# Scores of the next group issued ahead of values and rotated values; on ScalarE the exponential ahead of a copy

**Profile.** How to read it: one execution, slowest core, us unless ns; L and a number is a source line. 1 busy time by engine, 2 the same in 40 slices (tenths; PEclk the granted TensorE clock), 3 DMA queues, 4 the chain that set the end, 5 groups by cost and what they waited for, 6 DMA issues and landing times.

```text
span 737.5 us, 12274 instructions
## 1 busy us (share of the span) xinstructions
PE 700.7 (95%) x4074; PEld 557.2 (76%) x4074; DVE 523.7 (71%) x850; ACT 406.5 (55%) x748; POOL 95.2 (13%) x88
## 2 busy tenths in 40 slices
PE   8999999999999999998999999999898989999993
PEld 6788887888888888777667678867766647888883
DVE  5657779667746676666887676676688978677766
ACT  5343233323346667756776676765676764554552
POOL 2000000047000900000000000000004001303703
PEclk9999999999999999999999999999999999999998
DMA  7547552355455766667898766656788633533451
GB/s 256 194 171 250 206 182 79 105 178 180 162 185 179 250 195 206 190 214 226 270 361 268 232 223 220 227 186 223 229 279 293 205 100 129 169 130 129 154 173 59
DMA packets 70679, 145.07 MB, mean 197 GB/s; under 512 B 7920, under 2 KB 8192, under 8 KB 69984
## 3 DMA queue, kind: packets, MB, share of 16 engines
q1 hardware_dynamic: 69200, 137.26, 56.5%
q0 software_dynamic: 1200, 6.70, 2.4%
q10 hardware_dynamic: 224, 0.39, 0.2%
HBM read 142.23 MB, written 2.10 MB: 196 GB/s over the span
## 4 chain that ended last, share of the span: by engine, by line
PE 87%; DVE 5%; issue 3%; DMA 2%; ACT 1%; POOL 1%; SPq 0%; ACTq 0%; DVEq 0%; POOLq 0%
PE bank L585 37%; PE acc L585 16%; PE acc L897 8%; PE bank L797 8%; PE bank L877 8%; PE bank L762 7%; DMA a_raw<-a 1%; PE bank L775 1%; PE bank L828 1%; DMA b_raw<-b 1%; PE bank L619 1%; DVE score L1644 1%; POOL resid L558 1%; DVE b_lo L1382 1%; DVE score L1652 0%
## 5 line engine op out<-in xcount | busy, mean ns | idle before, releaser
L1382 DVE TENSOR_TENSOR a_lo<-a_raw,a_hi 128x1024 fp32r<-128x1024 f32 (+3 forms) x47 | 57.8, 1231 | 78.9 <-ACT a_hi L1090 68.1
L585 PE MATMUL bank<-feat_hi,a_hi 128*128 128x512 f32 x260 | 101.8, 392 | 1.2 <-DVE a_lo L1382 1.2
L585 PE MATMUL bank<-feat_lo,a_hi 128*128 128x512 f32 x260 | 101.2, 389 | 0.0
L585 PE MATMUL acc<-b_hi,tile_hi 128*128 128x512 f32 x224 | 87.4, 390 | 1.0 <-DVE tile_lo L1382 1.0
L585 PE MATMUL acc<-b_hi,tile_lo 128*128 128x512 f32 x224 | 87.2, 389 | 0.0
L797 PEld LDWEIGHTS bank<-t_ring,xn 128*128 128x128 f32 x512 | 63.4, 195 | 8.7 <-issue 7.2
L1107 ACT ACTIVATE tile_hi<-pair 128x512 fp32r<-128x512 f32 x53 | 33.3, 628 | 66.3 <-DVE pair L1444 36.3
L585 PE MATMUL bank<-feat_hi,a_lo 128*128 128x512 f32 x172 | 67.0, 389 | 0.0
L897 PE MATMUL acc<-u_sb,prob_t 32*128 32x512 f32 x512 | 64.8, 616 | 1.4 <-ACT u_sb L1281 1.4
L485 POOL TENSOR_SCALAR scale<-moments 128x4 f32<-128x4 f32 (+1 forms) x9 | 2.5, 283 | 489.5 <-DVEq L1505 489.2
L1250 ACT ACTIVATE t_ring<-bank 128x512 f32<-128x512 f32 x64 | 38.1, 595 | 49.8 <-PE bank L762 49.3
(11 more groups left out here) (161 smaller groups left out, 1660.6 us busy)
## 6 DMA issues: line engine op xcount, KB each, us to landing
wq<-wqn SPq DMA_DIRECT2D x64, 256.0 KB, 3.2
wqi<-ax SPq DMA_DIRECT2D x64, 256.0 KB, 3.6
wv<-wvh SPq DMA_DIRECT2D x64, 256.0 KB, 3.8
wo<-bx SPq DMA_DIRECT2D x64, 256.0 KB, 4.2
a_raw<-w SPq DMA_DIRECT2D x22, 512.0 KB, 3.7
wk<-ax SPq DMA_DIRECT2D x43, 256.0 KB, 4.2
a_raw<-a SPq DMA_DIRECT2D x21, 512.0 KB, 5.3
b_raw<-b SPq DMA_DIRECT2D x34, 256.0 KB, 2.6
```

What stands on the lines that cost most here:

```text
L585: mm = pe.matmul(out_ap, w, x, start=start and k == 0, stop=stop and k == len(products) - 1, skip_group_check=True)
L1382: return dve.tensor_tensor(out_ap, whole, high, ALU.subtract)
```

**Timings so far.**

| what | value |
|---|---|
| median of 3 runs | 738.38 us (736.16 to 739.62) |
| profiled execution, its own time | 739.4 us |
| its span | 737.5 us |
| TensorE matmuls busy | 700.7 us, 95% |
| TensorE weight loads busy | 557.2 us, 76% |
| VectorE busy | 523.7 us, 71% |
| ScalarE busy | 406.5 us, 55% |
| TensorE in the chain that ended last | 87% |

**Reference program.**

```python
x = _rmsnorm(hidden_states, ln_weight)
h_q = (x @ w_q.T).reshape(b, lq, H, DH)
h_k = (key_value_states @ w_k.T).reshape(b, lk, H, DH)
h_v = (key_value_states @ w_v.T).reshape(b, lk, H, DH)
score = jnp.einsum('bqhd,bkhd->bhqk', h_q, h_k) + position_bias[None]
score = jnp.where(m, score, -jnp.inf)       # m = attention_mask[:, None]
score = jnp.where(m, jax.nn.softmax(score, axis=-1), 0.0)
attn = jnp.einsum('bhqk,bkhd->bqhd', score, h_v).reshape(b, lq, H * DH)
return hidden_states + attn @ w_out.T
```

**Modification.** On TensorE the two parts of the next group's scores, which ended the iterations j = 1 and j = 2, now follow the weighing of the values. In shared blocks this puts them ahead of the key products, the values and the rotated values (`outer`), in late blocks ahead of the rotated values. On ScalarE, in the same iterations, the exponential of head n + 1 comes ahead of the copy of the rotated values. In all others the order stays.

```diff
@@ -967,6 +967,8 @@
                         values(n)
                     if 2 <= n < HN:
                         weigh(n - 2)
+                    if few and 1 <= j <= 2 and 0 <= g and g + 1 < HALVES * GROUPS:
+                        group_scores(g + 1, j - 1)
                     if not few and 0 <= n < HN and j < 2:
                         for m in range(n + 1, n + 2 + j):
                             head_scores(m)
@@ -994,8 +996,6 @@
                     if not low and n == UP_30:
                         pe.wait_ge(added_ok, HN)
                         up(A30 % 2, 0, HALVES * F1, low=False, last=True, into=bank[2])
-                    if few and 1 <= j <= 2 and 0 <= g and g + 1 < HALVES * GROUPS:
-                        group_scores(g + 1, j - 1)
                     if not few and j == 3 and -1 <= n < HN - 1:
                         head_scores(n + 1)
 
@@ -1308,13 +1308,16 @@
                     copy_values(n)
                 if n in FEATURES_2:
                     chunk(2, FEATURES_2[n], bank[0])
+                exp_first = n >= 0 and n % GH in (1, 2)
+                if exp_first:
+                    exponentials(n + 1)
                 if late:
                     copy_outer(n - 1)
                 if n == FEATURES_1 or n == FEATURES_1 + 1:
                     chunk(1, 2 * (n - FEATURES_1) + 1, bank[0])
                 if n >= 1 and not late:
                     copy_outer(n - 1)
-                if 0 <= n + 1 < HN:
+                if 0 <= n + 1 < HN and not exp_first:
                     exponentials(n + 1)
                 if n == 3 * BLOCK + 4:
                     act.wait_ge(v_mm, 3 * BLOCK)
```

**Predicted.** The prediction took TensorE, busy 95% of the span, to bound the kernel and summed its waits opened (plus 6.3 us) and closed (minus 5.5 us) to 739.0 us, no change that counts, range 734.5 to 742.5 us.

**Effect.** Run time stayed within half a per cent, down by 0.4%.

| | before | after |
|---|---|---|
| median of 10 runs each, same chip | 737.88 us | 734.63 us |
| lowest to highest | 736.16 to 740.17 | 732.8 to 736.66 |
| span of the profiled execution | 737.5 us | 734.8 us |
| TensorE matmuls busy | 700.7 us | 700.1 us |
| ScalarE busy | 406.5 us | 405.2 us |

The ratio is 0.996, with a 95% interval of 0.9949 to 0.9971: 3.25 us less (737.88 - 734.63). It is a small gain, but it is clear of the measurement's uncertainty, and the prediction had none: its sum was 0.8 us more.

The account below looks back on a forecast made before the run.

Parts of the forecast that it names:

- one price for all seven groups in the late blocks: Second half of each block: TensorE waits for the next copy instead of a key copy, plus 0.3 us each, 2 us.
- Shared heads with key products: Heads 1, 5, 33, 37: TensorE stands about 0.8 us for the copy of the rotated queries, plus 3.3 us.
- Shared heads without key products: Scores fill values' waits for transposed probabilities: four whole, minus 4 us; half of three at second heads, minus 1.5 us.
- +1 us at head 9: At head 9 the moved scores no longer hide a copy of features: plus 1 us.
- The earlier exponential: Exponential ahead of the copy on ScalarE: helps VectorE only, no TensorE wait in the attention was for a probability; nothing.
- shorter softmax chain: The like way to faster: some 734 us; chance of faster by over 0.5% was 0.25.
- The strongest way to slower: Rotated values' copy and those behind it come later: 0.5 us in each of 15 groups, about 746 us; slower, 0.27.

Follow-up runs that it names:

- the first four experiments: Edits of the changed kernel: scores moved without ScalarE's new order, 0.9972; that order alone, 1.0007; move at heads 25, 26, 29, 30 alone, 0.9946; all but these, 1.0023.

**Why the prediction missed.**

The change moved the scores of the next group ahead of other work on TensorE; the prediction was 739.0 us (734.5 to 742.5), a sum of 0.8 us more than before. (Added to the 738.38 us then known, that is 739.2 us; the slip is too small to matter.) Measured were 734.63 us against 737.88 us, 0.4% less. The time lies just inside the range, but the direction was wrong.

**The main cause of the gain.** The moved scores fill waits of TensorE for copies that ScalarE makes, and these were worth more than the waits that the move opens. At eight heads of the shared blocks (9, 10, 13, 14, 41, 42, 45 and 46) that is 5.1 us by the traces, and with the move made there alone the kernel took 732.9 us, 0.9938 (0.9921 to 0.9955) of the time before. At four heads of the second block (25, 26, 29 and 30) the rotated values stood directly behind key products and waited for ScalarE to copy those out of the bank they share: four waits of up to 1.01 us, 3.5 us in all. The moved scores fill them, 4.0 us less in all, and with the move made at these four heads alone the kernel took 733.68 us, 0.9946 (0.9926 to 0.9966). Against this stand 3.7 us lost at heads 1, 5, 33 and 37, 1.9 us at the five late groups without key products, and 0.3 us in the last heads. The first gain was in the forecast, the second was not, and it decides the sign: with the full change but these four heads the kernel took 738.95 us, 1.0023 (1.0009 to 1.0036), a small loss.

**The step that failed: one price for all seven groups in the late blocks.** The prediction read one timeline of a late block, at head 21, found there a wait of 0.96 us which the new order would make 0.3 us longer, and charged 0.3 us to all seven groups. For the five groups without key products the size held (0.31 to 0.44 us each), but the mechanism only at heads 21 and 53. At heads 17 and 49 there was no wait before, and the scores now stand 0.27 us; at head 57 it was transposes of features that had waited (0.80 us), and now the scores stand 0.85 us. That the price fits there is luck. For the groups of heads 25 and 29 it had the wrong sign: -2.1 us each. The keys run seven heads ahead, so the last seven heads of the second block make the keys of the next shared block. The prediction counted key products by the block of the head instead of by the head plus seven. The list of waits it quoted had the clue: four waits of the rotated values for a key copy, 3.5 us, which were exactly these. With -4.2 us at them in place of +0.6 us the prediction's own sum of +0.8 us becomes -4.0 us, where -3.25 us was measured; the other terms were off by less, and together by 0.7 us the other way.

**Shared heads with key products, +3.3 us forecast.** The forecast was that at heads 1, 5, 33 and 37 TensorE would stand for the copy of the rotated queries it has just made. Right: +3.7 us by the traces. With the first part of the scores put back at these four heads the kernel took 730.32 us, 0.9901 (0.9885 to 0.9918) of before, against 0.996 with the full change. At three of the heads the copy of the rotated queries was the wait, as said. At head 1 it was VectorE's add of the last mask (1.22 us), which the prediction did not look at; it ended 0.19 us behind that copy.

**Shared heads without key products, -5.5 us, and +1 us at head 9.** The forecast was that the scores would cover the copy of the transposed probabilities for which the values waited. Right in mechanism and nearly in size: -6.3 us (three steps of -0.48, one of -1.15, two of -1.23 and one of -1.22) and +1.13 us.

**The earlier exponential, forecast at nothing.** Its reason was that none of TensorE's waits in the attention was for a probability. One was: at head 63, 0.81 us before the change, behind the end of the stretch that was read. Alone the earlier exponential gave 1.0007 (0.9991 to 1.0022), nothing. With the scores moved it counts: without it TensorE waits 1.80 us there, with it 0.25 us, and over the attention the trace with it gains 3.3 us and the one without it 2.4 us. That is 0.9 us from one trace of each; the timed runs (0.996 with it, 0.9972 without) differ by as much, with intervals that overlap. That the measured time is close to the 734 us which the prediction named for a shorter softmax chain is luck.

**The strongest way to slower**, about 0.5 us in each of the 15 groups because the copy of rotated values comes later, did not occur: at no head of the traces did the rotated values' copy become a new wait.

The Trainium skill, "Perfetto Trace Analysis", section "Optimization Strategy", advises to find the gaps on the engine that limits, and which semaphore releases each. That advice fits this case: the gaps shown above at heads 5, 10, 21, 25 and 26 each ended 0.1 to 0.2 us after one copy of ScalarE. What went wrong was that only one gap of a kind was looked up.

**What to carry to other kernels.**

Moving a block of work in an engine's program does two things: it opens a wait for what the block needs, and it fills the wait of whatever now stands behind it. Price both for every kind of iteration, and find the kinds from the offsets of the pipeline (here, keys seven heads ahead), not from the loop's own sections. A line of the wait list can name a kind, as the one with four waits for a key copy did here. When gain and loss lie in different iterations, make the move conditional: leaving out one of the two parts at four heads turned 0.4% into 1.0%. And read the waits to the end of the stage, as the last heads here had one of another kind.

**What the runs showed of the hardware.**

The timing of the in-order engines repeats to hundredths. The step at head 25 was -1.24, -1.24 and -1.23 us in the full change, with the four heads alone, and without the shared heads with keys, and moves in different places added up almost without interaction.

TensorE's granted clock dropped briefly at head 53 in four of the eight traces, where TensorE had idled about 2 us, with a split of 1.05 us on ScalarE ahead of the copies it waited for. These are 4 us at the same place of the work in the stretch view (busy time of TensorE, its weight loads, VectorE, ScalarE, GpSimd, then granted clock, DMA share, GB/s) before:

```profile
560.00:564.00 4.00, 4.00 (x22) 3.81 (x22) 3.71 (x11) 1.73 (x4) 1.41 (x3) 0.60 0.95 347
```

and with the move at four heads alone:

```profile
556.00:560.00 4.00, 4.00 (x31) 3.49 (x30) 3.70 (x11) 2.59 (x6) 1.62 (x3) 1.00 0.88 312
```

The 16 matmuls of scores took 3.18 us in the first and 1.95 us in the second, though the idle time ahead was 1.90 us in both. A mean of 0.60 is a mixture of the two levels, 1.2 and 2.4 GHz; the Trainium skill, "TensorE: Matmul & The Clock Gate", section "What's actually happening", has these two as the only ones and ties the lower to an engine that was idle, with which the traces agree in that the drop came in or just behind an idle time (1.90 to 2.29 us in the four traces with it), though not with every one: in the other four it stayed at 1.00 after 1.90 or 2.28 us. The dip costs 1.2 us on these matmuls and 1.6 us on the whole head: in the two traces without it in which the scores of head 53 were not moved, head 53 is 1.62 us shorter than before the change. Single spans of this kernel differ by that much for no reason in the program. The traces before and after the change both have the dip, so it does not enter their comparison.

The timed executions scatter with the clock too. Of the 23 of the kernel before that were taken with the first four experiments, the ten with a mean granted clock of 0.995 took 737.0 us on average, the twelve with 0.993 took 738.2 us. With the move at four heads alone, three of four executions had 0.994 or 0.995 and took 733.6 us on average, 3.3 us less than those before at the same clocks (737.0 us). So its gain stands, but part of its lead over the full change may be the clock. What decides whether the dip comes was not tried.
